# Gated cross-attention and FFN block: x loads and output stores two tiles at a time, Wq and Wk loaded on SyncE's queue, and the engines' programs reordered

**Trace summary.** The page is one execution under the profiler, slowest core; times in us unless marked ns, Lnnn a source line. Parts: engine busy times, 40 slices in busy tenths (PEclk is TensorE's granted clock), DMA queues, the critical chain, the costliest instruction groups (busy, mean ns, idle before and its releaser), DMA issues.

```text
span 128.2 us, 1986 instructions
## 1 busy us (share of the span) xinstructions
PE 118.5 (92%) x517; PEld 57.9 (45%) x517; DVE 103.3 (81%) x241; ACT 82.5 (64%) x206; POOL 79.4 (62%) x149
## 2 busy tenths in 40 slices
PE   6989998999999889999999999999999999999920
PEld 2444453564644445745544444444444444445400
DVE  0069889999999967997999799779999487491962
ACT  0453799899999958969968959917444323423330
POOL 2056879562059762689899789988876566215110
PEclk9999999999999999999999999999999999999995
DMA  2989999799999985898898969998996845772062
GB/s 55 337 235 376 337 229 228 155 211 167 278 229 208 242 245 88 124 199 167 152 212 213 236 151 196 130 240 203 278 175 202 154 92 128 151 215 84 16 229 82
DMA packets 58042, 24.51 MB, mean 191 GB/s; under 512 B 50864, under 2 KB 53424, under 8 KB 58032
## 3 DMA queue, kind: packets, MB, share of 16 engines
q1 hardware_dynamic: 57024, 23.99, 83.8%
q10 hardware_dynamic: 1008, 0.40, 1.4%
HBM read 7.87 MB, written 4.19 MB: 94 GB/s over the span
## 4 chain that ended last, share of the span: by engine, by line
PE 58%; DVE 14%; DMA 4%; ACT 4%; SPq 3%; issue 2%; POOL 1%; POOLq 0%; DVEq 0%
PE ffn_ps L1065 10%; PE ffn_ps L1067 10%; PE ffn_ps L1066 10%; PE pv_ps L1065 8%; PE pv_ps L1066 7%; PE pv_ps L1067 7%; DVE p_parts L746 5%; DMA xt<-x_parts 4%; SPq L181 3%; DVE neg_max L738 2%; DVE w_max L830 2%; ACT probs L475 2%; PE front_ps L1067 1%; PE front_ps L1065 1%; PE front_ps L1066 1%
## 5 line engine op out<-in xcount | busy, mean ns | idle before, releaser
L1065 PE MATMUL pv_ps<-pt,xt 128*128 128x512 f16 x64 | 24.3, 379 | 1.3 <-DMA pt<-p_parts 0.7
L1066 PE MATMUL pv_ps<-pt,xt 128*128 128x512 f16 x64 | 24.3, 379 | 0.0
L1067 PE MATMUL pv_ps<-pt,xt 128*128 128x512 f16 x64 | 24.3, 379 | 0.0
L1065 PE MATMUL ffn_ps<-w_hi,zt 128*128 128x512 f16 x60 | 22.8, 379 | 0.0
L1066 PE MATMUL ffn_ps<-w_hi,zt 128*128 128x512 f16 x60 | 22.7, 379 | 0.0
L1067 PE MATMUL ffn_ps<-w_lo,zt 128*128 128x512 f16 x60 | 22.7, 379 | 0.0
L527 ACT ACTIVATE wqk_full<-ffn_ps,f_unit 128x512 bf16<-128x512 f32 x15 | 10.2, 681 | 11.8 <-PE ffn_ps L1067 11.8
L520 ACT ACTIVATE z_parts<-zn 128x512 f16<-128x512 f32 x15 | 9.4, 626 | 12.9 <-POOL zn L342 12.9
L318 POOL TENSOR_SCALAR xn<-x_rows,x_nm,x_rstd 128x512 f32<-128x512 f32 x16 | 13.8, 861 | 4.6 <-DVE x_parts L759 3.9
L342 POOL TENSOR_SCALAR zn<-y_rows,y_nm,y_rstd 128x512 f32<-128x512 f32 x16 | 15.3, 954 | 1.7 <-issue 1.5
L785 DVE TENSOR_TENSOR z_parts<-zn,z_parts 128x512 f16<-128x512 f32 x15 | 11.1, 748 | 3.5 <-ACT z_parts L520 3.3
(11 more groups left out here) (130 smaller groups left out, 233.6 us busy)
## 6 DMA issues: line engine op xcount, KB each, us to landing
x_rows<-in_x SPq DMA_DIRECT2D x16, 256.0 KB, 4.8
out<-y_rows SPq DMA_DIRECT2D x15, 256.0 KB, 2.3
ctx_rows<-in_ctx SPq DMA_DIRECT2D x4, 512.0 KB, 6.7
ws_rows<-in_L_ffn_weight SPq DMA_DIRECT2D x1, 1024.0 KB, 11.5
scale_all<-in_L_ffn_scale SPq DMA_DIRECT2D x1, 256.0 KB, 11.6
xt<-x_parts SPq DMA_TRANSPOSE x16, 3.7
pt<-p_parts SPq DMA_TRANSPOSE x16, 3.2
zt<-z_parts SPq DMA_TRANSPOSE x15, 3.2
```

The source lines that it names most:

```text
L1065: pe.matmul(dst, lhs_hi, rhs_hi, start=start, stop=False)
L1066: pe.matmul(dst, lhs_lo, rhs_hi, start=False, stop=False)
L1067: return pe.matmul(dst, lhs_hi, rhs_lo, start=False, stop=stop)
```

**Timings so far.**

- time, median of 3 runs: 130.44 us (130.33 to 130.87)
- the profiled execution's own time: 130.24 us
- its span in the profile: 128.2 us
- TensorE matmul busy: 118.5 us (92%)
- VectorE busy: 103.3 us (81%)
- ScalarE busy: 82.5 us (64%)
- GpSimd busy: 79.4 us (62%)
- DMA: 24.51 MB, mean 191 GB/s
- x tile load, 256 KB, x16: 4.8 us from issue to landing
- x transposition, x16: 3.7 us from issue to landing
- store of a tile, 256 KB, x15: 2.3 us from issue to landing

**Task.**

```python
def _L0_xattn_ref(teacher_logits, teacher_features, Wq, bq, Wk, bk):
    query = jnp.einsum('bnc,dc->bnd', teacher_features, Wq) + bq
    key = jnp.einsum('bnc,dc->bnd', teacher_features, Wk) + bk
    attention = jax.nn.softmax(jnp.einsum('bnd,bmd->bnm', query, key), axis=-1)
    return jnp.einsum('bln,bmn->blm', teacher_logits, attention)
def _L0_ffn_ref(x, weight, scale):
    out = jnp.einsum('bln,nk->blk', x, weight) * scale
    v_norm = jnp.maximum(jnp.linalg.norm(out, axis=-1, keepdims=True), EPS)
    out = out * (jnp.tanh(v_norm) / (v_norm + EPS))
    o_norm = jnp.maximum(jnp.linalg.norm(out, axis=-1, keepdims=True), EPS)
    return out * jnp.minimum(MAX_NORM_RATIO / o_norm, 1.0)
x = x + jnp.tanh(g_xattn[0]) * _L0_xattn_ref(_layernorm(x, axis=-1), ctx_1024, Wq, bq, Wk, bk)
x = x + jnp.tanh(g_ffn[0]) * _L0_ffn_ref(_layernorm(x, axis=-1), weight, scale)
```

**Patch.** x of batches 1 to 3 is loaded as two tiles (512 KB) per DMA, and the output of batches 0 to 2 is stored so; the waits go by the first tile's semaphore of each pair. Wq and Wk are loaded by SyncE behind context 0 instead of by ScalarE. The lists of all five engines are reordered; no compute step is added or dropped. Cut to its core:

```diff
+            def load_wqk(i):
+                sp.dma_start(wqk_rows[:, i * C:(i + 1) * C], (wq, wk)[i]).then_inc(wqk_in, 16)
+            def load_x_pair(b, h):
+                sp.dma_start(x_rows[:, b, 2 * h:2 * h + 2, :], x[b, 2 * h * P:(2 * h + 2) * P, :].rearrange("(t p) n -> p t n", p=P))\
+                  .then_inc(x_in[b][2 * h], 16)
+            def store_pair(b, h):
+                sp.wait_ge(final_done, T * b + 2 * h + 2)
+                sp.dma_start(out[b, 2 * h * P:(2 * h + 2) * P, :].rearrange("(t p) n -> p t n", p=P), y_rows[b % 2][:, 2 * h:2 * h + 2, :])\
+                  .then_inc(stored[b][2 * h], 16)
 # SyncE
             load_ctx(0)
+            load_wqk(0)
+            load_wqk(1)
...
-            load_x(1, 0)
-            load_x(1, 1)
+            load_x_pair(1, 0)
+            load_x_pair(1, 1)
             turn_p(0, 0)
-            load_x(1, 2)
...
             turn_p(1, 3)
+            turn_x(1, 1)
             load_ctx(3)
-            turn_x(1, 1)
-            load_x(3, 0)
-            load_x(3, 1)
+            turn_x(1, 2)
+            load_x_pair(3, 0)
             turn_z(0, 0)
             turn_z(0, 1)
...
-            store(0, 0)
+            store_pair(0, 0)
...
 # ScalarE
-                act.wait_ge(x_in[b][l], 16)
+                act.wait_ge(x_in[b][l - l % 2], 16)
...
-            act.dma_start(wqk_rows[:, 0:C], wq).then_inc(wqk_in, 16)
-            act.dma_start(wqk_rows[:, C:2 * C], wk).then_inc(wqk_in, 16)
...
 # VectorE
-                    dve.wait_ge(stored[b - 2][l], 16)
+                    dve.wait_ge(stored[b - 2][l - l % 2], 16)
...
-            x_lo(1, 0)
-            p_lo(1, 1)
             add_attention(0, 0)
-            p_lo(1, 2)
+            p_lo(1, 1)
             stats_y(0, 0)
+            p_lo(1, 2)
+            row_inv(1, 3)
+            add_attention(0, 1)
+            row_max(2, 0)
+            moments_y(0, 0)
             p_lo(1, 3)
-            moments_y(0, 0)
-            add_attention(0, 1)
...
 # TensorE
             energy(0, 0)
+            turn_ctx(2, 0)
             energy(0, 1)
+            turn_ctx(2, 1)
             energy(0, 2)
             energy(0, 3)
-            turn_ctx(2, 0)
             project(1, 0)
             project(1, 1)
-            turn_ctx(2, 1)
+            project(2, 0)
             energy(1, 0)
             energy(1, 1)
             energy(1, 2)
-            project(2, 0)
             project(2, 1)
...
             energy(2, 0)
+            attend(0, 2)
             energy(2, 1)
+            attend(0, 3)
             energy(2, 2)
-            attend(0, 2)
-            attend(0, 3)
             energy(2, 3)
             attend(1, 0)
+            attend(1, 1)
+            attend(1, 2)
             turn_ctx(3, 0)
-            attend(1, 1)
             turn_ctx(3, 1)
             ffn(0, 0)
...
```

More of the change, by code:

```diff
@@ L214, in _ @@
             turn_p(0, 3)
-            load_x(1, 3)
-            load_x(2, 0)
+            load_x_pair(2, 0)
             turn_x(0, 2)
-            load_x(2, 1)
-            load_x(2, 2)
+            load_x_pair(2, 1)
             turn_x(0, 3)
-            load_x(2, 3)
             turn_p(1, 0)
@@ L226, in _ @@
             turn_p(1, 3)
+            turn_x(1, 1)
             load_ctx(3)
-            turn_x(1, 1)
-            load_x(3, 0)
-            load_x(3, 1)
+            turn_x(1, 2)
+            load_x_pair(3, 0)
             turn_z(0, 0)
             turn_z(0, 1)
-            load_x(3, 2)
-            turn_x(1, 2)
+            turn_x(1, 3)
+            load_x_pair(3, 1)
+            turn_z(0, 2)
             turn_p(2, 0)
-            turn_x(1, 3)
             turn_p(2, 1)
-            turn_z(0, 2)
+            turn_p(2, 2)
             turn_z(0, 3)
             turn_x(2, 0)
-            turn_p(2, 2)
             turn_p(2, 3)
-            store(0, 0)
+            store_pair(0, 0)
             turn_x(2, 1)
-            load_x(3, 3)
             turn_z(1, 0)
-            store(0, 1)
             turn_z(1, 1)
             turn_x(2, 2)
-            store(0, 2)
+            turn_z(1, 2)
             turn_x(2, 3)
-            turn_z(1, 2)
-            turn_p(3, 0)
+            store_pair(0, 1)
             turn_z(1, 3)
             turn_x(3, 0)
+            turn_p(3, 0)
+            turn_z(2, 0)
             turn_p(3, 1)
+            turn_z(2, 1)
             turn_p(3, 2)
             turn_p(3, 3)
[L259 to L262, removed]
             turn_x(3, 1)
+            store_pair(1, 0)
             turn_x(3, 2)
-            turn_z(2, 1)
-            store(1, 2)
-            store(1, 3)
+            store_pair(1, 1)
             turn_z(2, 2)
@@ L270, in _ @@
             turn_x(3, 3)
-            store(2, 0)
             turn_z(3, 0)
+            store_pair(2, 0)
             turn_z(3, 1)
             turn_z(3, 2)
-            store(2, 1)
-            store(2, 2)
-            store(2, 3)
+            store_pair(2, 1)
             store(3, 0)
@@ L281, in _ @@
             store_second_half(3, 3)
-            for b in range(B):
-                for l in range(T):
-                    sp.wait_ge(stored[b][l], 32 if (b, l) == (LAST, T - 1) else 16)
+            for b in range(LAST):
+                for h in range(2):
+                    sp.wait_ge(stored[b][2 * h], 16)
+            for l in range(T):
+                sp.wait_ge(stored[LAST][l], 32 if l == T - 1 else 16)
         @block.gpsimd
@@ L359, in _ @@
             rstd_x(0, 1)
+            rstd_x(0, 2)
             norm_x(0, 1)
-            rstd_x(0, 2)
             norm_x(0, 2)
@@ L369, in _ @@
             mean_x(1, 1)
+            mean_x(1, 2)
             norm_x(0, 3)
             rstd_x(1, 0)
+            mean_x(1, 3)
             norm_x(1, 0)
@@ L374, in _ @@
             norm_x(1, 1)
-            mean_x(1, 2)
-            mean_x(1, 3)
             rstd_x(1, 2)
+            mean_x(2, 0)
             rstd_y(0, 0)
-            mean_x(2, 0)
             norm_z(0, 0)
+            norm_x(1, 2)
+            rstd_x(1, 3)
             mean_x(2, 1)
-            rstd_x(1, 3)
-            norm_x(1, 2)
+            rstd_x(2, 0)
             norm_x(1, 3)
@@ L386, in _ @@
             norm_z(0, 1)
-            rstd_x(2, 0)
+            rstd_y(0, 2)
             mean_x(2, 2)
+            norm_z(0, 2)
             norm_x(2, 0)
             rstd_x(2, 1)
-            rstd_y(0, 2)
-            norm_z(0, 2)
+            mean_x(2, 3)
             rstd_y(0, 3)
-            mean_x(2, 3)
+            rstd_y(1, 0)
             norm_z(0, 3)
+            mean_x(3, 0)
+            norm_z(1, 0)
+            norm_x(2, 1)
+            rstd_x(2, 2)
             norm_o(0, 0)
[L397 to L401, removed]
+            mean_x(3, 1)
+            norm_x(2, 2)
+            rstd_x(2, 3)
+            rstd_x(3, 0)
             rstd_y(1, 1)
-            norm_x(2, 2)
+            norm_x(2, 3)
+            mean_x(3, 2)
             norm_z(1, 1)
-            rstd_x(2, 3)
-            mean_x(3, 1)
-            norm_x(2, 3)
+            norm_x(3, 0)
             norm_o(0, 1)
             rstd_y(1, 2)
+            rstd_x(3, 1)
             norm_z(1, 2)
-            mean_x(3, 2)
             rstd_y(1, 3)
-            rstd_x(3, 0)
+            norm_x(3, 1)
             norm_z(1, 3)
+            rstd_y(2, 0)
+            rstd_x(3, 2)
+            norm_o(1, 0)
             mean_x(3, 3)
[L416 to L422, removed]
             norm_z(2, 0)
-            norm_x(3, 2)
             rstd_y(2, 1)
             norm_z(2, 1)
+            norm_x(3, 2)
+            norm_o(1, 1)
+            rstd_x(3, 3)
             norm_x(3, 3)
@@ L566, in _ @@
             weights_qk_hi()
+            gate_tanh()
             x_hi(0, 0)
             copy_q(0, 0)
+            copy_ct(1, 0)
             x_hi(0, 1)
-            copy_ct(1, 0)
-            gate_tanh()
             x_hi(0, 2)
+            turn_hi(2, 0)
             exp(0, 0)
+            turn_hi(2, 1)
+            row_factor(0, 0)
             exp(0, 1)
-            row_factor(0, 0)
             p_hi(0, 0)
@@ L579, in _ @@
             p_hi(0, 1)
-            turn_hi(2, 0)
+            exp(0, 3)
             row_factor(0, 2)
-            exp(0, 3)
             copy_q(1, 0)
@@ L585, in _ @@
             row_factor(0, 3)
-            turn_hi(2, 1)
             p_hi(0, 3)
             sum_x(1, 0)
+            project_hi(2, 0)
             sum_x(1, 1)
+            sum_x(1, 2)
             square_x(1, 0)
             exp(1, 0)
-            square_x(1, 1)
[L593 to L601, removed]
@@ L602, in _ @@
-            exp(1, 3)
-            p_hi(1, 1)
-            sum_x(1, 2)
+            sum_x(1, 3)
+            project_hi(2, 1)
+            x_hi(0, 3)
+            row_factor(1, 0)
+            exp(1, 1)
+            p_hi(1, 0)
+            x_hi(1, 0)
+            exp(1, 2)
+            row_factor(1, 1)
+            sum_x(2, 0)
+            p_hi(1, 1)
+            square_x(1, 1)
             row_factor(1, 2)
             p_hi(1, 2)
+            exp(1, 3)
```

(308 more changed lines are left out.)

13 lines of the change are left out of this document (4 added, 9 removed).

**After the run.** Change in run time: +2.7%.

The changed kernel takes 134.16 us (133.80 to 134.92, 4 runs) against 130.66 us (130.33 to 131.20) for the kernel before: a ratio of 1.0272, 95% interval 1.0212 to 1.0331. The profiled execution took 134.32 us, with a span of 132.2 us against 128.2. The one profiled execution of the kernel before, at 130.24 us, was quicker than all four timed ones, so differences of less than about 1 us between single traces show little.

What follows compares the result with a forecast made beforehand. The prediction took TensorE to bound the kernel nearly everywhere, with 2.7 us of waits to win. Terms of -0.6 us (x tile), -0.3 (issue) and +0.4 (new waits) gave -0.5 us: 129.9 us, range 128.4 to 131.7.

Steps and rivals of the forecast that it cites:

- The step that failed: At the loads of Wq and Wk: moving them puts the same bytes ahead of x, gaining 0.2 us at most.
- the sum of -0.5 us: Whole kernel: -0.6 us for the x tile, -0.3 for issue, +0.4 for new waits where the order is tighter.
- TensorE bounds the kernel, and the change can only win its 2.7 us of waits: After TensorE's warm-up: no matmul is removed, so its waits, 2.7 us together, are the ceiling of the gain, 2.1%.
- The wait for the x transposition goes, -0.6 us: TensorE's wait for a transposed x tile: goes, as turn_x(1, 1) is put ahead of the load of context 3; -0.6 us.
- about 0.7 stays for the probabilities: TensorE's wait for transposed probabilities: stays near 0.7 us; about 1.4 us more VectorE work ahead of p_lo(1, 3) is mostly hidden.
- The issue wait ahead of the energies of batch 1 may go: TensorE's 0.6 us of issue: the interleaved energies may save it; counted as -0.3 us in the sum.
- The strongest way to slower: x_lo(1, 2) late, attend(1, 2) waits 1.5 us; paired 512 KB loads delay probability transpositions some 0.3 us more: 131.6 us.

**Why the prediction was wrong.**

The prediction was 129.9 us, from 128.4 to 131.7; the kernel takes 134.16 against 130.66.

**The step that failed** is that moving Wq and Wk "puts the same bytes ahead of x and gives 0.2 us at most". This term was counted in bytes, and the sum of -0.5 us left it out. The move is the main cause of the slowdown: with only these two loads moved, and nothing else of the change, the kernel took 134.99 us against 131.19 (3.0%, interval 2.1 to 3.9); with them put back and all the rest kept it took 131.88 us (0.7%, interval 0.3 to 1.1).

**How the move costs.** It sends Wq and Wk behind 512 KB of context, and it also leaves the loads of the two biases and the two gates, 128 packets of 4 bytes each, at the head of ScalarE's queue, the first issued at 0.73 us and not at 1.67. From 5 to 7 us the DMA engines then moved 0.13 MB where the kernel before moved 0.54. Wk is issued at 1.78 us and lands 6.7 us later, and the first x tile reaches VectorE at 9.59 us instead of 6.54. That tile sets the start: VectorE's list has its statistics ahead of the context copy that the projection needs, and both the tile and the projection are 3.05 us late. With the four small loads left out, and Wq and Wk still behind the context, Wk landed after 3.7 us, the x tile was 0.95 us late and not 3.05, and the kernel took 131.02 us, 0.2% less than before, within the noise. So the place behind the context isn't enough to make the loss; the small loads in flight with it are needed. In the kernel before they ran as well, but were issued behind Wk, and 0.54 MB still moved in those 2 us. Moved behind the first four x tiles on SyncE's queue they let the x tile come at 7.40 us, but then context 1 came 1.5 us later than before, and the kernel took 133.26 us (2.0%, interval 1.3 to 2.6). The Trainium skill, page "DMA: Bandwidth & Descriptors", section "Issuing engines are not separate DMA queues", says that DMAs of all issuing engines end up on the same 16 DMA engines and interleave there. The trace agrees as far as it goes: small loads on ScalarE's queue slowed loads that SyncE had issued. SyncE's issuing slowed as well: contexts 1 and 2 together took 2.41 us to issue, against 1.10 before and 0.98 without the small loads. Where between issue and landing the small loads hold the others up, in making the packets or in moving them, the runs don't show; that stays open.

**How 3 us became 5.5.** The first projection started 3.05 us late. TensorE had idled 1.9 us for Wk, its granted clock fell to 0.50 (1.2 of 2.4 GHz) at about 9.2 us, it idled another 1.2 us for the copy, and the eight matmuls took 6.08 us instead of 3.67. The first attend was 4.75 us late. The prediction had no term for the clock. With nine filler matmuls in the first of the two waits the projection took 5.37 us and the first attend started 0.84 us sooner in that trace. The time, 133.44 us, 2.0% above the kernel before (1.0 to 3.0), doesn't settle what the clock costs at the end. The four runs with the small loads behind x give a size: 132.6 and 132.7 us at a mean granted clock of 0.998 and 0.997, 133.8 and 134.1 at 0.978 and 0.976. The Trainium skill, page "TensorE: Matmul & The Clock Gate", section "Part 1: The HAM clock gate (the "warmup" mystery)", gives 1.2 GHz for an idle TensorE and 2.4 GHz for a busy one. The two levels of the trace agree. Not every wait was followed by a fall: behind one of 2.4 us, with the small loads left out, the projection ran at full clock.

**TensorE bounds the kernel, and the change can only win its 2.7 us of waits.** Right, and it is why nothing paid the loss back: from the first attend to the last matmul TensorE waited 1.3 us before and 0.4 after, and the stretch took 94.1 us and 93.4.

**The wait for the x transposition goes, -0.6 us; about 0.7 stays for the probabilities.** The first part is right. The x wait is gone, and none came at attend(1, 2) instead; with the old lists and only Wq and Wk moved it was still there, at 1.1 us. The second part was near by luck: the wait for probabilities that had been 0.7 us shrank to 0.2, and another of 0.4 came ahead of the first attend. With Wq and Wk put back, the first of these was 0.7 again.

**The issue wait ahead of the energies of batch 1 may go.** It went in the changed kernel: behind the late projection the k copy was done at 27.1 us, 0.4 before TensorE came to it. With Wq and Wk back it was 1.8 us, not 0.6, and the rest of the change, forecast at -0.5 us, made the kernel 0.7% slower instead (0.3 to 1.1). The new VectorE list has an x step and a probability step ahead of the k copy, and in the profile with the gates' tanh moved back too (132.45 us, 1.2% over the kernel before) these took 1.76 us each beside GpSimd's scaling of the weights. That this overlap is the cause was read from the traces and not tried by itself. It fits that without the small loads the same list waited only 0.36 us: there the scaling started at 15.91 us, not at 17.9, and the probability step took 0.74. With Wq and Wk back TensorE also waited 1.2 us for context 1, where it had waited 0.3; why that load was late is open. ScalarE's wait of 3.1 us for the gates was a suspect and isn't the cause: moving the tanh back took it away and the kernel didn't get faster.

**The strongest way to slower** was sought in late x parts and in the paired loads, at 131.6 us. Neither is what happened. Pairs weren't tried alone. All kernels with pairs took 93.4 to 93.6 us from the first attend to the last matmul, against 94.1 without, so no cost of theirs and of the new order together shows there. (The kernel before with only Wq and Wk moved, without pairs, took 93.7.)

**What to carry to other kernels.**

A load that gates the first matmul must be judged by when it lands, with everything that is in flight beside it on any queue, and not by the bytes ahead of it; here four loads of 4 bytes per partition made the difference between 131.0 and 134.2 us. Ask what a moved DMA leaves at the head of the queue it came from. Look in every engine's list for the load that the first matmul really hangs on: here it was an x tile that the projection doesn't even read. And a new wait on TensorE can cost twice: once for the wait (3.05 us here), and once for a slower clock behind it (2.41 us in the projection).

**What the runs showed of the hardware that wasn't expected.**

- Four loads of 0.5 KB, 4 bytes per partition, can bring a lull. With them first on ScalarE's queue the DMA engines moved 63 GB/s from 5 to 7 us, without them 324, and with them behind Wq and Wk, as in the kernel before, 270. With them behind x on SyncE's queue the lull came from 8 to 10 us, at 56 GB/s.
- A 0.5 KB load took up to 7.2 us from issue to landing in the changed kernel, longer than the 6.7 us of the 128 KB of Wk.
- VectorE's two-input steps on 128x512 from SBUF took up to 1.76 us while GpSimd ran its 128x512 products, and 0.68 or 0.74 us in the median; its reductions from PSUM kept their 0.68 us beside the same products.
- TensorE's clock fell to 0.50 behind a wait of 1.9 us in the changed kernel and of 1.4 us with the filler, and not behind one of 2.4 us without the small loads, nor behind one of 1.9 us with them behind x.
